# Attention on TensorE: the turn of the maxima placed behind the masks and scores

**Trace summary.** How to read it: one execution, slowest core, us unless ns; L and a number is a source line. 1 busy time by engine, 2 the same in 40 slices (tenths; PEclk the granted TensorE clock), 3 DMA queues, 4 the chain that set the end, 5 groups by cost and what they waited for, 6 DMA issues and landing times.

```text
span 477.9 us, 19048 instructions
## 1 busy us (share of the span) xinstructions
PE 375.7 (79%) x7098; PEld 297.6 (62%) x7099; DVE 354.4 (74%) x831; ACT 293.4 (61%) x685; POOL 269.2 (56%) x378
## 2 busy tenths in 40 slices
PE   1647776798999999988878879789899899999300
PEld 0422333677777777776657668667788788899200
DVE  3797876579798999989987777777676666666244
ACT  2534776677878777775656665556677677676200
POOL 5499976124254866768471777677754445544400
PEclk9985998799999999999999999999999999999755
DMA  8722494000000110101320112222333212210098
GB/s 259 229 83 73 132 246 177 3 4 5 5 3 15 33 33 27 34 29 36 85 64 1 37 48 70 60 72 81 107 111 97 68 45 67 68 41 31 33 284 243
DMA packets 40606, 37.46 MB, mean 78 GB/s; under 512 B 4208, under 2 KB 35568, under 8 KB 40272
## 3 DMA queue, kind: packets, MB, share of 16 engines
q1 hardware_dynamic: 33104, 21.10, 16.2%
q0 software_dynamic: 5696, 13.64, 8.5%
q10 hardware_dynamic: 1728, 1.62, 1.1%
HBM read 22.65 MB, written 14.78 MB: 78 GB/s over the span
## 4 chain that ended last, share of the span: by engine, by line
PE 31%; DVE 18%; issue 17%; POOL 17%; ACT 8%; DMA 7%; ACTq 1%; SPq 1%; DVEq 0%; POOLq 0%
POOL slots L545 9%; PE R L821 5%; DVE vz L1321 5%; PE R L807 4%; PE R L809 3%; PE R L808 3%; DMA qc<-ys 3%; ACT pr L1028 2%; PE M L695 2%; DMA slots<-rows,posi 2%; PE M L597 2%; PE M L698 2%; POOL x L489 2%; DVE rden L1168 2%; ACT qc L1023 2%
## 5 line engine op out<-in xcount | busy, mean ns | idle before, releaser
L553 POOL DMA_INDIRECT ys<-kc,early x78 | 80.1, 1026 | 65.3 <-ACT kc L1035 47.2
L1161 DVE TENSOR_REDUCE negx<-R 128x8 bf16<-128x1024 f32 x64 | 78.0, 1219 | 18.2 <-PE R L669 17.5
L1326 DVE TENSOR_TENSOR pr<-vz,pr 128x512 f16<-128x512 f32 x78 | 54.3, 697 | 42.7 <-ACT pr L1028 42.7
L1028 ACT ACTIVATE pr<-vz 128x512 f16<-128x512 f32 x78 | 49.1, 630 | 59.8 <-DVE vz L1321 57.4
L545 POOL DMA_INDIRECT slots<-rows,posi x64 | 64.6, 1009 | 26.1 <-issue 16.8
L1007 ACT ACTIVATE pr<-R 128x1024 f32<-128x1024 f32 x64 | 65.6, 1025 | 17.6 <-PE R L681 15.2
L821 PE MATMUL R<-wdx,pr 128*128 x936 | 59.9, 221 | 8.1 <-DVE pr L1326 6.0
L695 PE MATMUL M<-pr,vz 128*32 128x128 f32 x1024 | 53.9, 281 | 11.3 <-DVE oT L1174 11.1
L821 PEld LDWEIGHTS R<-wdx,pr 128*128 128x128 f16 x936 | 55.6, 99 | 11.4 <-issue 10.5
L1321 DVE SCALAR_TENSOR_TENSOR vz<-R,qc 128x512 f32<-128x512 f32 x78 | 53.7, 688 | 12.0 <-ACT qc L1023 10.3
L698 PE MATMUL M<-pr,oz 128*32 128x128 f32 x1024 | 52.4, 274 | 0.0
(11 more groups left out here) (199 smaller groups left out, 962.8 us busy)
## 6 DMA issues: line engine op xcount, KB each, us to landing
early<-slots SPq DMA_DIRECT2D x39, 132.0 KB, 2.3
qc<-ys SPq DMA_DIRECT2D x16, 256.0 KB, 4.6
slots<-wdx SPq DMA_DIRECT2D x1, 2112.0 KB, 12.1
x<-in_x SPq DMA_DIRECT2D x4, 512.0 KB, 9.1
ctxT<-in_ctxT SPq DMA_DIRECT2D x8, 256.0 KB, 2.8
rows<-in_wgT POOLq DMA_DIRECT2D x4, 512.0 KB, 4.3
rows<-in_wuT POOLq DMA_DIRECT2D x4, 512.0 KB, 4.6
wdx<-in_wdT SPq DMA_DIRECT2D x1, 2048.0 KB, 8.1
```

Of the source, the lines that this page charges most:

```text
L553: pool.indirect_dma_start(out=ys[:, :], out_offset=bass.IndirectOffsetOnAxis(ap=xt[:, ring, h, P:P + 1].bitcast(I32), axis=0), in_=yw[:, r ...
L1028: act.activation(hidh[:, 2 * par + hf], hid[:, 2 * par + hf], ACT.Identity).then_inc(s_hh, 1)
L1161: dve.tensor_reduce(negx[:, half, 64 * half:64 * half + 64].rearrange("p (i w) -> p i w", i=2)[:, :, 0:HG], R[:, 2 * (u % 3):2 * (u % 3) + ...
```

**Timings so far.**

| what | value |
|---|---|
| time, median of 3 runs | 481.08 us (478.61 to 481.15) |
| profiled execution: its time | 479.66 us |
| profiled execution: its span | 477.9 us |
| mean granted clock of TensorE | 0.945 of full speed |
| busy TensorE / VectorE / ScalarE / GpSimd | 79% / 74% / 61% / 56% of the span |

**Task.**

```python
scores = jnp.einsum('bhqd,bhkd->bhqk', query, key_) * scale
causal = jnp.tril(jnp.ones((Sq, Sq), bool))
scores = jnp.where(causal[None, None], scores, -jnp.inf)
attn = jax.nn.softmax(scores, axis=-1)
x = jnp.einsum('bhqk,bhkd->bhqd', attn, value)
...
x = x + _L0_xattn_ref(_layernorm(x, axis=-1), ctx_1024, ctx_1024, ...)
x = x + _L0_ffn_ref(_layernorm(x, axis=-1), L0_ffn_gate_w, L0_ffn_wg, L0_ffn_wu, L0_ffn_wd)
```

**Modification.** The product that turns the maxima is issued behind the scores instead of ahead of the masks. The wait for the maxima (`s_nm`) stays at its place.

```diff
                 aside(u)
                 if u < NU:
                     pe.wait_ge(s_nm, u + 1)
-                    pe.matmul(M1[:, MAXT:MAXT + P], negx[:, u % 2, :], identb[:], start=True, stop=True).then_inc(s_mT, 1)
 
                 if u + 1 < NU:
                     after(pe, s_pr, u - 1)
...
                 if u + 1 < NU:
                     mm.then_inc(s_sc, 1)
                 if u < NU:
+                    pe.matmul(M1[:, MAXT:MAXT + P], negx[:, u % 2, :], identb[:], start=True, stop=True).then_inc(s_mT, 1)
                     shift(u)
```

**Estimate beforehand.** The prediction took TensorE to pace attention: 28.5 us of growth over 62 units, less 15.2 us falling into idle time, gives 13.3 us; 481.1 + 13 = 494 us, with a range of 486 to 502.

**Effect.** New time over old: 1.0367, so slower.

| what | before | after |
|---|---|---|
| median of 4 runs each | 480.15 us | 498.73 us (495.51 to 503.37) |
| ratio after / before, 95% interval | | 1.0367 [1.0303, 1.0431] |
| first turn to last turn | 84.6 to 247.6: 163.0 us | 86.2 to 270.6: 184.4 us |
| last turn to the end of the span | 477.9 - 247.6 = 230.3 us | 501.6 - 270.6 = 231.0 us |

The kernel became slower, by 18.6 us between the medians; the ratio compares the means, 480.0 and 497.7 us, and leaves out the slowest execution of the changed kernel. This slowest one is the profiled one: 503.37 us at a mean granted clock of 0.924, where the others took 495.5 to 498.8 us at 0.941 to 0.943.

A forecast was written before the change was run, and what follows sets the result against it.

The forecast's parts named there:

- TensorE paces attention, VectorE close behind: In attention's 64 units, between 160 and 180 us, TensorE is busy 18.65 of 20 us and VectorE 18.23 us.
- The trip from turn to shift is 0.61 us and nothing hides it any more: On TensorE in each unit, masks and scores covered the 0.61 us from turn to shift; after the change nothing does.
- A round grows by the 0.46 us of masks and scores: Each unit's order on TensorE grows from 0.61 to 1.07 us, 28.5 us over 62 units.
- 15.2 us of it fall into idle time: TensorE's present idle time absorbs 9.6 us before the products with the values and 5.6 us before the turn.
- Some idle time stays unused, some of the loss is taken back behind attention, and the two cancel: VectorE's load leaves some idle time unused, GpSimd's scatters catch up behind attention; unsized, taken to cancel.
- The other side, VectorE's loop as the true pace and scores that start 0.15 us sooner: VectorE's maxima loop sets attention's pace; earlier scores win 9 us, ending at 472 us; faster by over 0.5%: 0.07.

**Why the prediction was right, with one term too small.**

The main cause is one wait. The turned maxima go from TensorE over ScalarE's copy back to TensorE, and this trip takes 0.60 us from the start of the turn to the start of the shift. Before the change the masks and scores of the same round ran inside it; after it they run ahead of it, and 63 rounds have TensorE waiting for the copy, 23.5 us in all where it was 0.4 us. With the changed order kept and that wait alone taken away (the shift reads an older tile), the kernel took 482.56 us instead of 498.73; with the old order and the same replacement it took 479.2, beside 481.12 for the kernel before. So about 14 us are the open trip and 3.4 us are the order by itself.

Point by point:

- **TensorE paces attention, VectorE close behind.** Right. Of the 23.7 us between the two profiled spans, 21.4 lie between the first turn and the last (184.4 against 163.0 us), 1.6 ahead of the first turn and 0.7 behind the last. VectorE now waits 18.2 us for the sums to invert, which was 0.5 us.
- **The trip from turn to shift is 0.61 us and nothing hides it any more.** Right. It was 0.60 us in the changed kernel, also with the turn between masks and scores, and 0.59 us with the turn amid the masks. The more of TensorE's work stands ahead of the turn, the longer the stretch from the round's first product (mask or turn) to the shift, and the slower the kernel: 0.61 us gave 480 us, 0.82 gave 486.9, 0.93 gave 491.3, 1.16 gave 498.7. The changed order without the wait falls in line: its stretch is 0.72 us, and it took 482.56 us.
- **A round grows by the 0.46 us of masks and scores.** Too small; this is the term that was mis-sized. The round's stretch grew by 1.16 - 0.61 = 0.55 us. The missing 0.1 us is the change from products on 32 rows to the turn on all 128: the last score starts at 183.07 and the turn at 183.22, 0.15 us later, where the shift, also on 32 rows, started 0.04 us behind the last score before (201.03 to 201.07). It is a cost of the order alone, as the 3.4 us between the two orders without the trip are. The growth was also counted over 62 rounds; the loop has 64.
- **15.2 us of it fall into idle time.** Right in kind, a little small. Over the whole loop 17.9 us of waits for VectorE were there, and 1.3 us are left. Over a third of it lies at the end: the last twelve rounds hold 6.8 us of these waits, as much as 12 x 0.55 = 6.6 us, and they take 34.8 us before and 35.0 us after. The sum as it should have been is 64 x 0.55 - (17.9 - 1.3) = 18.6 us. Between the medians lie 18.6 us (498.73 - 480.15), 17.6 between the means without the slowest execution, and 20.5 in a second set of runs (500.98 - 480.49). That it meets the first of these exactly is luck.
- **Some idle time stays unused, some of the loss is taken back behind attention, and the two cancel.** Neither occurred to a size that matters: 1.3 us of the waits stayed, and from the last turn to the end it is 230.3 us before and 231.0 us after. Setting them equal had no ground; it did no harm because both are small.
- **The other side, VectorE's loop as the true pace and scores that start 0.15 us sooner.** It did not occur. VectorE's wait for scores rose from 17.5 to 23.3 us.

Rows at the end of the scores, of the kernel before and then of the changed kernel (PEld is a weight load, PE a product):

```profile
200.35 0.10 PEld L769 LDWEIGHTS M<-identb,negx 128*128 128x128 bf16 x1
...
200.46 0.22 PE L769 MATMUL M<-identb,negx 128*128 128x128 bf16 x1
...
201.03 0.21 PE L669 MATMUL R<-qc,kc 32*128 32x128 f16 x1
...
201.07 0.39 PE L681 MATMUL R<-negT,sel 32*128 32x128 bf16 x8
```

```profile
183.01 0.09 PEld L669 LDWEIGHTS R<-kc,qc 32*128 32x128 f16 x1
...
183.21 0.10 PEld L787 LDWEIGHTS M<-identb,negx 128*128 128x128 bf16 x1
```

```profile
183.07 0.21 PE L669 MATMUL R<-qc,kc 32*128 32x128 f16 x1
183.22 0.23 PE L787 MATMUL M<-identb,negx 128*128 128x128 bf16 x1
```

The load of the last score runs 0.06 us ahead of its product, and the turn's load starts only with its product when scores stand before it. In the kernel before, where a product on all 128 rows stood before the turn, the same load started 0.11 us ahead in this round (200.35 and 200.46). The Trainium skill, page "TensorE: Matmul & The Clock Gate", Part 2, says that TensorE pulls a weight load ahead of running products when the row groups do not conflict, or when the load goes to the background weight buffer. The scores' rows agree with the first condition; the load at 200.35 shares its rows with the products before it and would need the second, and no row tells which buffer a load goes to. That a late load is the cause of the 0.1 us was not tested by a run.

The predicted 494 us was 4.7 us under the median, inside the range. A second set of runs of the changed kernel gave 500.98 us (498.09 to 503.01). Part of this spread goes with TensorE's granted clock. Over both sets, executions at a mean clock of 0.94 took 495.5 to 499.2 us, those at 0.924 to 0.931 took 502.8 to 503.4 us. In the two that were profiled, of 503.37 and 503.01 us, the clock stood at 0.50 until about 101 us, where the kernel before left that level at about 90 us. In the first of them the first four rounds took 15.4 us against 10.8, 4.6 of the 21.4 us between first and last turn, and the other 59 rounds 169.1 against 152.2 us.

What stays open: why the clock rose later there, and the size of one gain. With half of the products with the values put into the gap in every second round, about 9 us were to be gained by the timeline; the kernel took 494.89 us, 3.8 us less than 498.73 and 6.1 less than 500.98. Waits that came back elsewhere in the rounds account for 2.5 us of what is missing; the remainder is open.

**What to carry to other kernels.**

A small product whose result must go through another engine and come back should be issued as early as its input allows, with independent work behind it; count the trip from start to start on the timeline and the work that stands inside it, and subtract the pauses that the engine already has. A kernel whose dependencies are all met just in time (0.61 us of trip over 0.61 us of turn, masks and scores) shows nearly no wait in the profile, 0.4 us here, and can still lose 3.7% by one instruction moved. The busy share of TensorE was 79% before and after; compare the period of a round instead: 48 rounds in 123.4 us before (2.57 us) and 43 in 123.3 us after (2.87 us), from the starts of the exponentials.

**What the runs showed of the hardware.**

- A turn on 128 rows behind products on 32 rows starts 0.15 us after the last of them, where a product on 32 rows starts 0.04 us after it; a product on 32 rows starts 0.15 to 0.16 us behind the turn. So the change costs about 0.1 us in either direction.
- The way from TensorE over a copy on ScalarE (128 x 128, 0.28 us) back to TensorE takes 0.60 us from start to start: 0.26 us from the turn to the copy, 0.28 us of copy and 0.06 us to the shift (183.22, 183.48, 183.76, 183.82).
- A pause of 0.37 us in every round went with a later rise of the clock. Both profiled executions of the changed kernel stood at 0.50 until about 101 us, though TensorE was busy 4.63 of 5 us from 92 to 97 us; the kernel before reached 1.00 by 92 us and was busy 4.60 of 5 us in the same window. The profiled executions of the other variants, none of which pauses in every round, left 0.50 between 90 and 94 us. No run isolates the pause as the cause. Other executions of the changed kernel had a mean clock like the kernel before, which suggests that the late rise does not come every time, but no trace shows it.
